# The last row tile's low products in a bank of their own, its tail by halves, and the score transpose one tile later

## The edit

The transpose of the left scores stands behind r-product 13 instead of 12, and ScalarE's steps that are placed by the same number move by one product too. For row tile 3 of the last block, the seven f_hi x r_lo products go last and into the bank `att[0]`, which row tile 0 no longer needs; a first mix takes `att[3]` without them, and a second mix, in two halves of 128 columns, adds them. Tanh, residual and statistics of that tile go by halves too. VectorE's instructions of the four row tiles are written out in an interleaved order.

```
@@ -52,7 +52,7 @@
 S6_AFTER = 11
 COLS_AFTER = 8
 EXPO_AFTER = 10
-ROW_AFTER = 12
+ROW_AFTER = 13
 WARM = 8
 BRIDGE = 1
 LEAD = 8
...
...
@@ -258,6 +265,10 @@
         def halves(r, t):
 
             return r[:, t, 0:2 * G0].rearrange("p (h d) -> p h d", h=2)[:, :, 0:D]
+
+        def half(h):
+
+            return slice(h * (D // 2), (h + 1) * (D // 2))
 
         def wait_sums(eng, b, it):
 
@@ -478,7 +489,13 @@
                     gated_gcn(NB - 1, it, NB + it)
                 if it + 1 < IT - 1:
                     gated_gcn(NB - 1, it + 1, NB + it + 1)
-                tanh_mix(NB - 1, it)
+                if it < IT - 1:
+                    tanh_mix(NB - 1, it)
+                else:
+                    for h in range(2):
+                        act.wait_ge(half_mixed, h + 1)
+                        nc.scalar.activation(th[:, it, half(h)], mix_c[:, it, half(h)], ACT.Tanh,
+                                             scale=0.5).then_inc(half_tanh, 1)
                 if it in GCN_BESIDE:
                     gate_tanh(GCN_BESIDE[it])
                 if it >= 1:
@@ -779,32 +796,62 @@
                 nc.vector.tensor_scalar(gate[:, it, :], th_z[:, it, :], 0.5, 0.5, ALU.mult,
                                         ALU.add).then_inc(gate_set, 1)
 
-            def tile_steps(it):
-
-
-                m, one = (NB - 1) * IT + it, slice(it, it + 1)
+            def row(it):
+                return (NB - 1) * IT + it
+
+            def den_of(it):
                 wait_sums(dve, NB - 1, it)
-                den_set = mark(nc.vector.tensor_scalar(den[:, one], att[it][:, D:D + 1], q[:, m:m + 1], EPS_SUM,
-                                                       ALU.mult, ALU.add))
-                if it + 1 < IT - 1:
-                    gates_of(it + 1)
+                return mark(nc.vector.tensor_scalar(den[:, it:it + 1], att[it][:, D:D + 1], q[:, row(it):row(it) + 1],
+                                                    EPS_SUM, ALU.mult, ALU.add))
+
+            def rden_of(it, den_set):
                 dve.wait_ge(dve_step, den_set)
-                rden_set = mark(nc.vector.reciprocal(rden[:, one], den[:, one]))
+                return mark(nc.vector.reciprocal(rden[:, it:it + 1], den[:, it:it + 1]))
+
+            def alpha_of(it, rden_set):
                 dve.wait_ge(dve_step, rden_set)
-                alpha_set = mark(nc.vector.tensor_scalar(alpha2[:, one], rden[:, one], q_un[:, m:m + 1],
-                                                         gate[:, it, 0:1], ALU.mult, ALU.mult))
+                return mark(nc.vector.tensor_scalar(alpha2[:, it:it + 1], rden[:, it:it + 1],
+                                                    q_un[:, row(it):row(it) + 1], gate[:, it, 0:1], ALU.mult, ALU.mult))
+
+            def aggr_of(it):
+                dve.wait_ge(stats_done, row(it) + 1)
+                return mark(nc.vector.bn_aggr(mv[:, it, :], stats[:, it, :]))
+
+            def var_of(it, mv_set):
+                dve.wait_ge(dve_step, mv_set)
+                nc.vector.tensor_scalar(var_eps[:, it:it + 1], mv[:, it, 1:2], EPS_VAR, None,
+                                        ALU.add).then_inc(var_set, 1)
+
+            def mix_of(it, alpha_set):
                 dve.wait_ge(dve_step, alpha_set)
                 mix_att(NB - 1, it, att[it][:, 0:D])
-                if it >= 1:
-                    tile_norm_bias(it - 1)
-                if it in GCN_BESIDE:
-                    gcn_of(GCN_BESIDE[it])
-                residual(NB - 1, it)
-                dve.wait_ge(stats_done, m + 1)
-                mv_set = mark(nc.vector.bn_aggr(mv[:, it, :], stats[:, it, :]))
-                dve.wait_ge(dve_step, mv_set)
-                nc.vector.tensor_scalar(var_eps[:, one], mv[:, it, 1:2], EPS_VAR, None,
-                                        ALU.add).then_inc(var_set, 1)
+
+            def first_mix(it, alpha_set):
+
+                dve.wait_ge(dve_step, alpha_set)
+                dve.wait_ge(mixb_done, row(it) + 1)
+                nc.vector.scalar_tensor_tensor(out=mix_a[:, it, :], in0=att[it][:, 0:D], scalar=alpha2[:, it:it + 1],
+                                               in1=mix_b[:, it, :], op0=ALU.mult, op1=ALU.add).then_inc(mixa_last, 1)
+
+            def second_mix(it):
+
+                dve.wait_ge(mixa_last, 1)
+                dve.wait_ge(low_high_done, 1)
+                for h in range(2):
+                    nc.vector.scalar_tensor_tensor(out=mix_c[:, it, half(h)], in0=att[0][:, half(h)],
+                                                   scalar=alpha2[:, it:it + 1], in1=mix_a[:, it, half(h)],
+                                                   op0=ALU.mult, op1=ALU.add).then_inc(half_mixed, 1)
+
+            def residual_by_halves(it):
+                for h in range(2):
+                    dve.wait_ge(half_tanh, h + 1)
+                    nc.vector.scalar_tensor_tensor(out=res[:, it, half(h)], in0=th[:, it, half(h)], scalar=0.5,
+                                                   in1=x_r[:, row(it), half(h)], op0=ALU.mult,
+                                                   op1=ALU.add).then_inc(half_res, 1)
+                    dve.wait_ge(half_res, h + 1)
+                    nc.vector.bn_stats(stats_last[:, h, :], res[:, it, half(h)]).then_inc(half_stats, 1)
+                dve.wait_ge(half_stats, 2)
+                return mark(nc.vector.bn_aggr(mv[:, it, :], stats_last[:]))
 
             def tile_norm_bias(it):
                 one = slice(it, it + 1)
@@ -822,10 +869,34 @@
             gcn_of(0)
             gcn_of(1)
             gates_of(0)
-            for it in range(IT):
-                if it == IT - 1:
-                    gates_of(it)
-                tile_steps(it)
+            d0 = den_of(0)
+            gates_of(1)
+            mix_of(0, alpha_of(0, rden_of(0, d0)))
+            gcn_of(2)
+            residual(NB - 1, 0)
+            var_of(0, aggr_of(0))
+            d1 = den_of(1)
+            gates_of(2)
+            mix_of(1, alpha_of(1, rden_of(1, d1)))
+            tile_norm_bias(0)
+            residual(NB - 1, 1)
+            d2 = den_of(2)
+            a1 = aggr_of(1)
+            r2 = rden_of(2, d2)
+            var_of(1, a1)
+            mix_of(2, alpha_of(2, r2))
+            gcn_of(3)
+            tile_norm_bias(1)
+            residual(NB - 1, 2)
+            gates_of(3)
+            d3 = den_of(3)
+            a2 = aggr_of(2)
+            r3 = rden_of(3, d3)
+            var_of(2, a2)
+            first_mix(3, alpha_of(3, r3))
+            second_mix(3)
+            tile_norm_bias(2)
+            var_of(3, residual_by_halves(3))
             normalise_last()
 
 
@@ -1042,13 +1113,26 @@
                     tail_adj(it + 1)
                 if it == IT - 1:
                     tail_adj(it)
-                for jt in range(JT - TAIL, JT):
-                    if it == 0:
-                        pe.wait_ge(fh_done, (last * JT + jt) // 2 + 1)
-                    high_part(last, jt, it)
-                    if it == 0:
-                        pe.wait_ge(fl_done, (last * JT + jt) // 2 + 1)
-                    low_part(last, jt, it)
+                if it < IT - 1:
+                    for jt in range(JT - TAIL, JT):
+                        if it == 0:
+                            pe.wait_ge(fh_done, (last * JT + jt) // 2 + 1)
+                        high_part(last, jt, it)
+                        if it == 0:
+                            pe.wait_ge(fl_done, (last * JT + jt) // 2 + 1)
+                        low_part(last, jt, it)
+                else:
+
+                    for jt in range(JT - TAIL, JT):
+                        nc.tensor.matmul(att[it][:, 0:HC], f_hi[:, jt % ST, it * P:(it + 1) * P], r_hi[:, jt, 0:HC],
+                                         start=False, stop=False, skip_group_check=True)
+                        low_part(last, jt, it)
+                    pe.wait_ge(mixc_done, last * IT + 1)
+                    for jt in range(JT - TAIL, JT):
+                        ins = nc.tensor.matmul(att[0][:, 0:D], f_hi[:, jt % ST, it * P:(it + 1) * P],
+                                               r_lo[:, jt, 0:D], start=(jt == JT - TAIL), stop=(jt == JT - 1),
+                                               skip_group_check=True)
+                    ins.then_inc(low_high_done, 1)
 
 
 def kernel(x, adj, L0_gnn_W_sa, L0_gnn_a_sa, L0_gnn_W_gcnb, L0_gnn_b_gcnb, L0_gnn_Wa, L0_gnn_ba, L0_gnn_Wb,
```

More of the change, by code:

```diff
@@ L143, in graph_layer @@
         stats = sb("stats", [P, IT, 6], F32)
+        stats_last = sb("stats_last", [P, 2, 6], F32)
         mean2 = sb("mean2", [P, IT], F32)
@@ L225, in graph_layer @@
         last_out = sem("last_out")
+        mixa_last = sem("mixa_last")
+        low_high_done = sem("low_high_done")
+        half_mixed = sem("half_mixed")
+        half_tanh = sem("half_tanh")
+        half_res = sem("half_res")
+        half_stats = sem("half_stats")
         stored = sem("stored")
```

## The computation

```
type_sum_a = adj @ x ;  type_sum_b = adj @ x
attn_a = sigmoid(concat(type_sum_a, x) @ Wa.T + ba)
attn_b = sigmoid(concat(type_sum_b, x) @ Wb.T + bb)
h = x @ W_sa
scores = (h @ a_left)[:, None] + (h @ a_right)[None, :]
e = where(adj != 0, exp(-leaky_relu(scores, 0.01)), 0)
x_a = (e / (sum(e, 1) + 1e-5)) @ h
x_b = adj @ (x @ W_gcnb) + b_gcnb
out = layernorm(x + sigmoid(attn_a * x_a + attn_b * x_b))
```

## Where the time went without the edit

| what | before |
|---|---|
| median of 3 runs | 181.49 us (181.31 to 181.72) |
| profiled execution, its own time / its span | 181.37 us / 179.3 us |
| TensorE busy | 171.0 us, 95% of the span |
| VectorE / ScalarE / GpSimd busy | 144.4 / 118.4 / 19.5 us |
| TensorE's granted clock, 165 to 175 us | 1.00 of full speed |
| waits of TensorE (weight loads included) of 0.3 us or more after the load | 0.4 us before L933, 0.3 us before L964 |
| chain that ended last, by engine | PE 79%, DVE 12%, DMA 2%, issue 2%, ACT 2% |
| tile 2's statistics end / its aggregation and variance end | 172.47 / 172.87 us |
| tanh of a row tile | 0.42 us |

### Its profile

The page is one execution under the profiler, slowest core; times in us unless marked ns, Lnnn a source line. Parts: engine busy times, 40 slices in busy tenths (PEclk is TensorE's granted clock), DMA queues, the critical chain, the costliest instruction groups (busy, mean ns, idle before and its releaser), DMA issues.

```text
span 179.3 us, 4045 instructions
## 1 busy us (share of the span) xinstructions
PE 171.0 (95%) x1462; PEld 139.3 (78%) x1462; DVE 144.4 (81%) x307; ACT 118.4 (66%) x205; POOL 19.5 (11%) x32
## 2 busy tenths in 40 slices
PE   7999999999999999999999999999999999999950
PEld 3445463888888888888888888888888888888840
DVE  1798899899996734978969679799593979999783
ACT  2276946799955629399269793890996859737340
POOL 0032300312122100000210000004000000040211
PEclk9999999999999999999999999999999999999997
DMA  5988680799999974800002000000200000003001
GB/s 150 404 192 146 93 177 24 234 213 211 213 215 202 208 128 122 355 0 2 4 0 117 0 0 0 0 0 0 117 0 4 0 4 2 0 0 122 30 29 59
DMA packets 5646, 16.92 MB, mean 94 GB/s; under 512 B 1264, under 2 KB 2048, under 8 KB 5504
## 3 DMA queue, kind: packets, MB, share of 16 engines
q0 software_dynamic: 2304, 8.39, 25.0%
q1 hardware_dynamic: 3328, 8.34, 13.0%
HBM read 23.01 MB, written 2.11 MB: 140 GB/s over the span
## 4 chain that ended last, share of the span: by engine, by line
PE 79%; DVE 12%; DMA 2%; issue 2%; ACT 2%; POOL 1%; POOLq 0%; DVEq 0%
PE gcn L948 15%; PE gcn L950 15%; PE att L964 15%; PE att L958 15%; PE att L960 15%; DVE r_lo L640 3%; DMA x_t<-in_xT 2%; PE att L881 2%; DVE x_parts L526 2%; ACT x_parts L372 1%; DVE peaks_x L537 1%; PE att L851 1%; DVE w_lo L551 1%; POOL top_x L318 1%; DVE x_t L701 1%
## 5 line engine op out<-in xcount | busy, mean ns | idle before, releaser
L958 PE MATMUL att<-r_hi,f_hi 128*128 128x257 f16 x256 | 61.6, 273 | 0.0
L960 PE MATMUL att<-r_lo,f_hi 128*128 128x256 f16 x256 | 61.5, 272 | 0.0
L948 PE MATMUL gcn<-r_hi,adj 128*128 128x258 f16 x256 | 60.0, 273 | 0.0
L950 PE MATMUL gcn<-r_lo,adj 128*128 128x258 f16 x256 | 59.8, 272 | 0.0
L500 DVE SCALAR_TENSOR_TENSOR f<-f,cap,adj 128x512 f32<-128x512 f32 x64 | 45.0, 746 | 18.0 <-ACT f L353 16.5
L964 PE MATMUL att<-r_hi,f_lo 128*128 128x257 f16 x256 | 44.9, 273 | 0.0
L353 ACT ACTIVATE f<-sl_wide,expo_b 128x512 f32<-128x512 f32 (+1 forms) x64 | 42.5, 714 | 0.7 <-DMA sl_wide<-sl_dram 0.7
L509 DVE TENSOR_TENSOR f_lo<-f,f_hi 128x1024 f16<-128x1024 f32 x32 | 39.0, 1220 | 3.5 <-ACT f_hi L360 2.7
L360 ACT CAST f_hi<-f 128x1024 f16<-128x1024 f32 x32 | 33.1, 1036 | 10.3 <-PE att L964 6.0
L964 PEld LDWEIGHTS att<-r_hi,f_lo 128*128 128x128 f16 x256 | 24.9, 97 | 3.5 <-DVE f_lo L509 0.3
L950 PEld LDWEIGHTS gcn<-r_lo,adj 128*128 128x128 f16 (+1 forms) x256 | 25.0, 98 | 3.3
(11 more groups left out here) (119 smaller groups left out, 144.1 us busy)
## 6 DMA issues: line engine op xcount, KB each, us to landing
adj<-in_adjT POOLq DMA_DIRECT2D x16, 512.0 KB, 7.5
x_r<-in_xrows SPq DMA_DIRECT2D x1, 2048.0 KB, 7.8
out_dram<-x_r SPq DMA_DIRECT2D x3, 512.0 KB, 2.7
x_t<-in_xT SPq DMA_DIRECT2D x2, 512.0 KB, 6.1
sl_wide<-sl_dram SPq DMA_DIRECT2D x1, 768.0 KB, 5.1
x_t<-in_xT SPq DMA_DIRECT2D x1, 640.0 KB, 7.7
w_f<-in_w SPq DMA_DIRECT2D x1, 512.0 KB, 4.9
out_dram<-x_r SPq DMA_DIRECT2D x4, 128.0 KB, 1.8
```

What stands on the lines that cost most here:

```text
L948: nc.tensor.matmul(gcn[it][:, 0:GC], a, r_hi[:, jt, G0:RC], start=(jt == 0), stop=False, skip_group_check=True)
L950: return nc.tensor.matmul(gcn[it][:, 0:GC], a, r_lo[:, jt, G0:RC], start=False, stop=(jt == JT - 1), skip_group_check=True)
L958: nc.tensor.matmul(att[it][:, 0:HC], f, r_hi[:, jt, 0:HC], start=(jt == 0), stop=False, skip_group_check=True)
L960: nc.tensor.matmul(att[it][:, 0:D], f, r_lo[:, jt, 0:D], start=False, stop=False, skip_group_check=True)
```

## Forecast, written ahead of the run

The prediction took TensorE to bound the kernel almost to the end, with tile 3's serial chain behind it. It summed 0.45 (transpose) + 0.05 (tail) = 0.5 us faster, giving 181.0 us, range 180.5 to 181.5.

## On the chip

The kernel needs nearly the same time, 0.48% less.

The changed kernel takes 180.84 us, the median of 12 runs (180.13 to 181.42), against 181.62 us for the kernel before in 12 runs beside it (181.31 to 182.05). The ratio is 0.9952 with a 95% interval of 0.9939 to 0.9964: faster by 0.87 us, worked out as 0.0048 x 181.62 (0.65 to 1.11 us by the interval); the two medians lie 0.78 us apart. The profiled execution of the changed kernel took 180.86 us, with a span of 178.8 us.

What follows compares the result with a forecast made beforehand.

Steps and rivals of the forecast that it cites:

- TensorE bounds the kernel until its last matmul: After the load TensorE runs without idle time except 0.45 us and 0.30 us, until its last matmul starts at 172.62.
- The transpose's wait is worth 0.45 us: Before the transpose of the left scores: moved behind product 13, TensorE no longer waits 0.45 us, and everything after moves.
- The row of scores comes later, but f_lo is still in time, with little slack: Transpose 0.7 to 0.85 us later; first f_lo ends near 38.9 instead of 38.13, wanted at about 39.7 or 39.3.
- Tile 3's denominator can start 0.6 us earlier: In the last block's tail: tile 3's den starts about 0.6 us before 172.93, no longer needing seven r_lo products.
- The chain behind it gets 0.5 us longer: Tile 3's serial steps from den on: a first mix of 0.48 and half steps make them 0.5 us longer.
- So the tail gains 0.0 to 0.1: End of the kernel, row tile 3: den's earlier start less the longer chain gains 0.0 to 0.1 us.
- The way to slower: Half steps cost 0.1 more on each of about five, late exponentials stall TensorE 0.4: about 181.9 us; slower 0.11.

## Afterwards

### Why the forecast held its range and was too small

The forecast was 0.5 us faster (181.0 us, range 180.5 to 181.5). Measured were 180.84 us, and a ratio that makes 0.87 us (0.65 to 1.11); the medians lie 0.78 us apart. The main cause is the later transpose: with nothing but that moved, the kernel before took 180.96 us against 181.47 (ratio 0.9970), and the stage from the small products to the first adjacency matmul went from 7.50 to 6.89 us, 0.61 us. The rest is the tail, 0.27 us: 12.35 us from tile 0's denominator to tile 3's variance step, against 12.62. The forecast's sum was 0.45 for the transpose and 0.05 for the tail: both terms were too small, and a third, TensorE's wait for the first f_lo (the low part of the exponentials), was put at nothing and took back 0.12 us in the profiled execution. That 181.0 lies only 0.16 us from the measured median is partly luck: it was built on 181.49 us for the kernel before, which took 181.62 in the runs beside the changed one; the gain itself was missed by 0.28 us by the medians, and by 0.37 by the ratio.

TensorE's timeline in the kernel before, with the two lines of products in front of the transpose and behind it:

```profile
26.36 0.59 PE L881 MATMUL att<-w_lo,x_parts 128*128 128x512 f16 x2
26.79 0.59 PE L881 MATMUL att<-w_hi,x_parts 128*128 128x512 f16 x2
...
27.93 0.59 PE L881 MATMUL att<-w_hi,x_parts 128*128 128x512 f16 x2
28.36 0.59 PE L881 MATMUL att<-w_lo,x_parts 128*128 128x512 f16 x2
```

- **TensorE bounds the kernel until its last matmul.** Right. With the transpose alone moved, the 0.61 us won at 28 us was still there at the end: the long stretch from the first adjacency matmul to the last block's first denominator took 131.45 us against 131.43. VectorE's work in the last block came earlier too: TensorE's wait of 0.3 us for f_lo near the end (0.30 us at 162.28) did not grow (0.31 us).
- **The transpose's wait is worth 0.45 us.** The mechanism was right and the size wrong: 0.61. The 0.45 us was the idle time that the trace prints before the transpose, and that counts from the printed end of the last matmul in flight, 26.79 + 0.59 = 27.38. What TensorE loses is the distance between starts. Before the change two matmuls of 512 columns started at 26.79, and pairs of them start every 0.43 us, so the next instruction could have started at 27.22; the transpose started at 27.83. That is 0.61 us, and in all five traces with the later transpose the stage is 0.60 to 0.61 us shorter. The Trainium skill says in "Perfetto Trace Analysis", section "Tensor Engine Instruction (MATMUL, LD_WEIGHTS)", that a matmul's end in the profile is computed and not observed. No run here shows whether it is; the trace shows that the printed end lies 0.16 us behind the moment at which the next matmul could have started.
- **The row of scores comes later, but f_lo is still in time, with little slack.** This held with the transpose alone, and failed by a little in the full change. Counted from the small products the transpose came 0.68 us later. With the transpose alone moved, f_lo ended 0.64 us later on that count, and TensorE did not wait. In the profiled execution of the full change f_lo came 1.03 us later, since the read-back of the row took 3.93 us from its issue to the first exponential where it had taken 3.58; TensorE waited 0.22 us, and lost about 0.11. In the five traces with the later transpose the read-back took 3.53, 3.56, 3.75, 3.93 and 4.00 us, and TensorE waited only in the last two, 0.22 and 0.29 us. So whether f_lo is in time depends on one DMA; why its time differs is open. The forecast's time at which TensorE wants f_lo, about 39.7, was right (39.74), but the 64 adjacency matmuls it names reach only to 38.86; the eight products with f_hi behind them make up the rest.
- **Tile 3's denominator can start 0.6 us earlier.** Too small: 0.76 us (8.92 us behind tile 0's against 9.68). Seven products at 0.11 us are 0.77, and that is what the denominator moved by; once VectorE's order lets it, it starts 0.04 us behind the last product that it needs.
- **The chain behind it gets 0.5 us longer.** Right: from the denominator to the variance step 3.43 us against 2.94. A first mix costs 0.52 us up to the next start. The half steps were estimated at 0.33 for a mix and 0.29 for the others. They were 0.35 for a mix, which reads TensorE's sums in PSUM, 0.31 for a tanh, and 0.28 to 0.30 for VectorE's steps on tiles in SBUF, the on-chip buffer of the other tensors; the two half mixes overlap and take 0.61 together, the two of the tanh 0.57. The Trainium skill gives in "VectorE: DVE Perf Modes", section "The TRN2 errata — SBUF-src ops pay a fixed extra latency per instruction", (N+151)/0.96 ns for an fp32 `tensor_tensor` addition of N columns, which makes an estimate of 0.29 us for 128 and 0.42 for 256. The rows of the residual, an fp32 `scalar_tensor_tensor` and not that addition, agree with the estimate: 0.28 to 0.29 us for 128 columns, 0.42 to 0.43 for 256, in the last block. By these rows a half of such a step costs two thirds of a whole, and halving bought almost nothing: with the second mix, tanh, residual and statistics whole, the chain took 3.47 us.
- **So the tail gains 0.0 to 0.1.** Too small, because the earlier start was: 0.76 us less 0.49 us of longer chain is 0.27 us.
- **Both parts of the tail are needed.** The forecast took them together, and the runs show that neither pays alone. With the interleaved order but all of tile 3's products in one bank, VectorE was ready and waited 0.76 us for TensorE's last matmul, and the tail took 12.61 us, as before. With the second bank and halves but VectorE's tiles one after the other, the denominator stayed behind tile 2's variance step and the longer chain made the tail 13.08 us, 0.46 longer than before. Two things ended the wait at the same moment, TensorE's last product at 172.89 and VectorE's last step of tile 2 at 172.87; only moving both moved the denominator by more than 0.06 us.
- **The way to slower** (half steps as dear as whole ones, and late exponentials that stall TensorE by 0.4 us) did not come: the half steps were within 0.02 us of their estimates, and the stall was 0 to 0.29 us.

By the traces the parts are 0.61 us for the later transpose and 0.27 for the tail, less 0.12 for the late f_lo where it stalls TensorE: 0.76 us in the two profiled executions. The timed runs, 0.78 us by the medians and 0.65 to 1.11 by the ratio's interval, agree with that and with the 0.88 us of an execution without the stall; they are too coarse to tell the two apart.

### What to carry to other kernels

On an engine that hardly stops, look for its few waits, and move the waiting instruction behind the next piece of independent work; size it by the distance of starts, not by the printed idle time, and check what the moved result feeds and how much slack is there. When an instruction is released by two things that end within hundredths of a microsecond of each other, neither change alone shows a gain: try both together before dropping either. Splitting steps of 256 columns into halves to overlap two engines pays only as much as the fixed part of each step leaves, here 0.03 to 0.04 us.

### What the runs showed of the hardware that was not expected

- An idle time of 0.45 us before a TensorE instruction stood for 0.61 us of lost starts.
- The read-back of the score row took between 3.53 and 4.00 us from the issue of its first part (256 KB) to the first exponential: 3.53 and 3.58 us with the transpose in its old place, 3.53 to 4.00 in five executions with the later one. The spread of 0.47 us decided whether TensorE waited for the first f_lo. Whether the later place makes the read-back longer is not shown.
- The time at which an execution got to the small products lay between 24.32 and 25.11 us in the seven traces, a spread of 0.79 us, about the whole gain. One profiled execution's own time can't size a change like this one; stages measured inside a trace agreed to 0.03 us between kernels that share the code of that stage, apart from the long stretch to the last block, which took 131.38 to 131.45 us where TensorE did not wait for the first f_lo, and 131.55 and 131.62 where it did.
